# A state-space block between two expert layers: the head of a unit is made in pieces up to two units ahead, the softplus is summed on VectorE, and the products of neighbouring experts are mixed

**Trace summary.** The page is one execution under the profiler, slowest core; times in us unless marked ns, Lnnn a source line. Parts: engine busy times, 40 slices in busy tenths (PEclk is TensorE's granted clock), DMA queues, the critical chain, the costliest instruction groups (busy, mean ns, idle before and its releaser), DMA issues. The chain is left out here.

```text
span 3360.8 us, 35775 instructions
## 1 busy us (share of the span) xinstructions
PE 2329.5 (69%) x8112; PEld 1243.4 (37%) x8112; DVE 2311.3 (69%) x3939; ACT 1660.2 (49%) x2484; POOL 2294.0 (68%) x1493
## 2 busy tenths in 40 slices
PE   2318998057787887877877878878778612279991
PEld 1206776023333332333333333333333212157770
DVE  4522111649999999999999999999999966411114
ACT  2313232356666676676666666766666433223320
POOL 4764656237778778778787787787787747745661
PEclk9999999568899998998999999989999955589995
DMA  8613333724444544444444444444444432033335
GB/s 292 191 41 112 97 101 84 200 84 144 148 157 143 156 154 140 159 148 151 153 153 146 155 147 156 153 143 155 145 155 150 133 98 92 22 81 103 100 95 156
DMA packets 402337, 452.92 MB, mean 135 GB/s; under 512 B 47588, under 2 KB 253088, under 8 KB 399968
## 3 DMA queue, kind: packets, MB, share of 16 engines
q1 hardware_dynamic: 361632, 420.75, 40.8%
q0 software_dynamic: 30720, 24.63, 2.7%
q10 hardware_dynamic: 9856, 6.29, 0.6%
HBM read 375.18 MB, written 88.83 MB: 138 GB/s over the span
## 5 line engine op out<-in xcount | busy, mean ns | idle before, releaser
L1336 POOL TENSOR_TENSOR Hst<-Hst,Cb 128x1024 f32<-128x1024 f32 x512 | 1200.9, 2355 | 397.3 <-DVE Hst L1269 392.8
L1434 PE MATMUL Y_a<-Hst,ident 128*128 128x512 f32 x2048 | 1060.0, 661 | 349.5 <-POOL Hst L1336 349.5
L1269 DVE TENSOR_TENSOR_SCAN Hst<-dA,DBX 128x512 f32<-128x512 f32 x1024 | 1188.3, 1201 | 1.3 <-ACT dA L1204 1.3
L1434 PEld LDWEIGHTS Y_a<-Hst,ident 128*128 128x128 f32 x2048 | 408.3, 208 | 961.7 <-POOL Hst L1336 530.5
L1264 DVE TENSOR_TENSOR DBX<-DTX,Bb 128x512 f32<-128x512 f32 x1024 | 652.7, 684 | 19.0 <-issue 11.7
L1204 ACT ACTIVATE dA<-dt,lt 128x511 f32<-128x511 f32 x1024 | 656.9, 711 | 14.5 <-ACT dblT L1129 13.4
L731 POOL DMA_INDIRECT y_rows<-ye,rows_out x320 | 392.6, 1227 | 305.7 <-DVE ye L712 227.7
L681 ACT ACTIVATE hT<-H,b 128x615 f32<-128x615 f32 x256 | 198.0, 774 | 437.0 <-PE H L656 436.8
L530 POOL DMA_INDIRECT xe_slots<-xn,sidx x256 | 257.4, 1005 | 109.5 <-issue 96.8
L666 PE MATMUL Y<-w,hT 128*128 128x128 f32 (+1 forms) x2560 | 301.5, 277 | 27.8 <-ACT hT L681 27.8
L656 PE MATMUL H<-xeT,w 128*128 128x512 f32 (+1 forms) x1024 | 299.2, 444 | 8.8 <-ACT hT L681 6.8
(11 more groups left out here) (137 smaller groups left out, 2464.1 us busy)
## 6 DMA issues: line engine op xcount, KB each, us to landing
Bb<-bc_rows SPq DMA_DIRECT2D x512, 256.0 KB, 3.7
Cb<-bc_rows SPq DMA_DIRECT2D x512, 256.0 KB, 3.4
w<-in_w SPq DMA_DIRECT2D x128, 256.0 KB, 2.9
xe_slots<-empty SPq DMA_DIRECT2D x10, 1983.4 KB, 24.0
xe<-xe_slots SPq DMA_DIRECT2D x64, 258.0 KB
yk<-y_rows SPq DMA_DIRECT2D x32, 512.0 KB, 6.3
y_rows<-zeros SPq DMA_DIRECT2D x8, 1024.0 KB, 14.5
r_head<-r SPq DMA_DIRECT2D x32, 256.0 KB, 3.7
```

Of the source, the lines that this page charges most:

```text
L1269: v_.tensor_tensor_scan(H[:, n % RH, h, :], dA[:, n % RA, h, :], DBX[:, h, :], 0.0, ALU.mult, ALU.add).then_inc(scanned, 1)
L1336: g_.tensor_tensor(H[:, n % RH], H[:, n % RH], Cb[:, s, :].unsqueeze(1).to_broadcast([P, EH, L]), ALU.mult).then_inc(h_times_c, 1)
L1434: ins = mm(Y[:, h, :], ident[:], H[:, n % RH, h, :], start=False, stop=(n == NST - 1))
```

**Timings so far.**

| engine | busy us | share of the span |
|---|---|---|
| TensorE, products (PE) | 2329.5 | 69% |
| VectorE (DVE) | 2311.3 | 69% |
| GpSimd (POOL) | 2294.0 | 68% |
| ScalarE (ACT) | 1660.2 | 49% |

**Computes.**

```python
x = L0_attn_x                                    # (16, 512, 128) float32, 8192 tokens
x = x + 0.5 * ffn(_layernorm(x), ...)            # 32 experts, two per token
x = x + ssm(_layernorm(x), ...)                  # two state-space layers
x = x + 0.5 * ffn(_layernorm(x), ...)

# ffn: the two best of 32 experts, at most 615 tokens per expert
logits = xt @ gate_w + gate_b
top_w, top_i = jax.lax.top_k(softmax(logits), 2)
he = gelu(einsum('ecd,edf->ecf', xe, w1) + b1)   # D = 128, F = 512
ye = einsum('ecf,efd->ecd', he, w2) + b2

# one state-space layer; D_INNER = 256, D_STATE = 16, D_CONV = 4, DT_RANK = 8
xz = einsum('bld,ed->ble', layernorm(x, w, b), in_w)
xc, z = split(xz, 2)
xc = silu(causal_conv(xc, cw) + cb)
dt, Bm, Cm = split(einsum('ble,re->blr', xc, xp_w), [8, 24])
dt = softplus(einsum('blr,er->ble', dt, dtp_w) + dtp_b)
dA = exp(dt[..., None] * A)
dBu = (dt * xc)[..., None] * Bm[:, :, None, :]
# for every token: h = dA_t * h + dBu_t ; y_t = einsum('ben,bn->be', h, C_t)
y = (ys + xc * Dp) * silu(z)
x = x + einsum('ble,de->bld', y, out_w)
```

**Patch.** In the state-space stage every piece gets a place p from -16 to 31 relative to its own unit: a negative p lies in the unit two before it, 0 to 15 in the unit before, 16 and more in the unit itself. The transpose, one convolution and the normalisation move to negative places, the copy to DTX to p = 20, and the gate of unit u - 1 stands behind state 2 of unit u. Silu reads its products straight from PSUM. The softplus has no mask: VectorE adds Ln, a constant and `rel` into `dt`, which GpSimd did before. Exp and Ln take a table set that holds both. `BY_POOL` is empty, so that the code for states made in another way isn't used.

In the expert layers the second product of expert e - 1 stands between the parts of the first product of expert e, `w2` is loaded later, the routing loops are unrolled, x has four loads in flight and is loaded ahead of the fills. In the first layer the reciprocal root of the variance is made on VectorE by three Newton steps, and no longer on GpSimd.

```diff
+        XA = 4
+        x_loaded = [sem(f"x_loaded{i}") for i in range(XA)]
...
-                per = -(-len(fills) // (NCH - 1))
-                fill_with = {c: fills[(c - 1) * per:c * per] for c in range(1, NCH)}
+                per = -(-(len(fills) - 5) // (NCH - 3))
+                fill_with = {c: fills[5 + (c - 3) * per:5 + (c - 2) * per] for c in range(3, NCH)}
+                fill_with[2] = fills[:5]
...
+                    def load_x(c):
+                        if c >= XA:
+                            own_wait(sp, spare_s, x_seen, c - XA + 1)
+                        sp.dma_start(X[:, c * CT:(c + 1) * CT, :], x_v[c]).then_inc(x_loaded[c % XA], 16)
+                    def load_r(c):
                         if c >= 2:
...
+                            own_wait(sp, spare_s, r_seen, c - 1)
+                        sp.dma_start(R[:, c * CT:(c + 1) * CT, :], r_v[c]).then_inc(r_loaded[c % 2], 16)
+                    if mix is not None:
+                        load_r(0)
+                    load_x(0)
+                    sp.dma_start(gate_w[:], w["gate_w"]).then_inc(gw_loaded, 16)
+                    sp.dma_start(gate_b[:], w["gate_b"].partition_broadcast(P)).then_inc(gb_loaded, 16)
+                    if mix is not None:
+                        sp.dma_start(nw_b[:], nw.partition_broadcast(P)).then_inc(nwb_loaded, 16)
+                        sp.dma_start(nb_b[:], nb.partition_broadcast(P)).then_inc(nwb_loaded, 16)
+                        load_r(1)
+                    for c in range(1, XA):
+                        load_x(c)
+                    if f == 0:
+                        sp.wait_ge(zeros_ready, 3)
+                    for c in range(2, NCH):
+                        if f == 0:
                             for dst, z, src, filled in fill_with[c]:
                                 sp.dma_start(dst[z], src[:]).then_inc(filled, 16)
+                        if mix is not None:
+                            load_r(c)
+                        if c + 2 >= XA and c + 2 < NCH:
+                            load_x(c + 2)
...
+                    def token_scalars(c, j, par):
+                        if not (isinstance(j, int) and j == 0):
+                            own_wait(dve, spare_d, xn_ready, c - 1)
+                        own_wait(dve, spare_d, mv_done, c + 1)
+                        ch = Chain(dve, newton, NEWTON_STEPS * c)
+                        ve, y, q = var_eps[:, par], rstd[:, par], ysq[:, par]
+                        ch.step(v.tensor_scalar(ve, mv[:, par, :, 1], EPS, None, ALU.add))
+                        ch.wait()
+                        ch.step(v.tensor_scalar(half_bits[:, par], ve.bitcast(I32), 1, None, ALU.arith_shift_right))
+                        ch.wait()
+                        ch.step(v.tensor_scalar(guess[:, par], half_bits[:, par], -1.0, float(0x5f3759df),
+                                                ALU.mult, ALU.add))
+                        ch.wait()
+                        for it in range(3):
+                            src = guess[:, par].bitcast(F32) if it == 0 else y
+                            ch.step(v.tensor_tensor(q, src, src, ALU.mult))
+                            ch.wait()
+                            ch.step(v.scalar_tensor_tensor(q, q, -0.5, ve, ALU.mult, ALU.mult))
+                            ch.wait()
+                            ch.step(v.scalar_tensor_tensor(y, q, 1.5, src, ALU.add, ALU.mult))
+                            ch.wait()
+                        ch.step(v.scalar_tensor_tensor(nmr[:, par], mv[:, par, :, 0], -1.0, y, ALU.mult, ALU.mult))
...
+                        ch.wait()
+                        dve.sem_inc(pool_ln, 4)
...
-                            own_wait(sp, spare_s, y_ready, e + 1)
-                            load_w2(sp, e + 2, par)
+                        if within(e, 1) and not (isinstance(e, int) and e == 0):
+                            own_wait(sp, spare_s, y_ready, e)
+                            load_w2(sp, e + 1, 1 - par)
...
+                    def results(e, jj, q, slots):
+                        j, par = pair(jj, q)
+                        if slots[0] == 0:
+                            pe.wait_ge(g_ready, 2 + KF * e + KF)
+                            pe.wait_ge(w2_loaded[par], 16 * j + 16)
+                            pe.wait_ge(y_copied, e + 1)
+                        for s in slots:
+                            at, n = SLOTS[s]
+                            for k in range(KF):
+                                ins = nc.tensor.matmul(Y[0:n, s * D:(s + 1) * D], hT[:, par, k, at:at + n],
+                                                       w2[:, par, k, :], start=(k == 0), stop=(k == KF - 1))
+                        if slots[-1] == NS - 1:
+                            ins.then_inc(y_ready, 1)
+                    BETWEEN = {1: (0, 1), 2: (2, 3), 3: (4,)}
                     def step(e, jj, q):
                         j, par = pair(jj, q)
                         pe.wait_ge(xt_copied, e + 2)
...
                                 ins = nc.tensor.matmul(H[:, k % 2, a:b], w1[:, par, k * P:(k + 1) * P],
                                                        xeT[:, par, a:b], start=True, stop=True)
                             ins.then_inc(h_ready, 1)
...
+                            if k == 2 and within(e, 1):
+                                transposes(e + 1, *after(jj, q))
+                            if k in BETWEEN and not (isinstance(e, int) and e == 0):
+                                results(e - 1, *((jj, q - 1) if q else (jj - 1, RO - 1)), BETWEEN[k])
                     transposes(0, 0, 0)
                     experts(pe.Fori, step)
+                    results(E - 1, E // RO - 1, RO - 1, tuple(range(NS)))
...
+                    def step(e, jj, q):
+                        if within(e, 1):
+                            copy_tokens(e + 1, *after(jj, q))
+                        if not (isinstance(e, int) and e == 0):
+                            add_bias(e - 1, (q - 1) % RO)
...
+    STATS_AT, AGGR_AT, GATE_AT, SUM_AT = -12, -9, 2, 12
+    SCALARS_AT, LOST_AT, DTX_AT = -9, 9, 11
+    NORM_AT, HT_AT, SILU_X_AT, SILU_Z_AT, RESIDUAL_AT, DBL_AT, PARTS_AT, EXP_AT, LN_AT, DTX_COPY_AT = -4, 2, 8, 8, 8, 12, 12, 12, 14, 20
+    XT_AT, CONV0_AT, CONV1_AT, Z0_AT, Z1_AT, PROJECT_AT, XPROJ_AT, DTPROJ_AT = -6, -5, -1, -1, -1, 1, 1, 4
+    BY_POOL = ()
...
     RB, RC, RA, RH = 4, 4, 8, 8
...
-    BANK = (0, 1, 0, 1, 0, 0, 1, 0)
-    MAKE_AT = {0: (3,), 1: (4,), 4: (5,), 6: (6, 7)}
-    PROJECT_AT = 3
-    LOST_AT, MASK_AT, SUM_AT = 10, 11, 12
-    EVICT_AT = {4: (0,), 5: (1, 2), 7: (3,), 8: (4,), 10: (5,), 12: (6, 7)}
...
+    EXP_LN = "natural_log_exp_and_others"
...
+        def start(pieces):
+            for n in range(-NST, NST):
+                pieces(0, 0, n, 0)
+                if n >= 0:
+                    pieces(1, 1, n - NST, 0)
+        def step(u, par, n, layer, pieces):
+            pieces(u, par, n + NST, layer_of(u, layer))
+            pieces(u + 1, 1 - par, n, layer_of(u + 1, layer))
+            if exists(u + 2):
+                pieces(u + 2, par, n - NST, layer_of(u + 2, layer))
...
-                        if n == 6 and more(u):
+                        if n == 0 and exists(u + 2):
                             load_head_residual(u + 2)
...
+                def scale_hT(v, w):
+                    act.wait_ge(xT_made, v + 1)
+                    nc.scalar.activation(hT[:, DC - 1:], HB[:, 0, :], ACT.Identity, bias=W[:, w, OLB:OLB + 1],
+                                         scale=W[:, w, OLW:OLW + 1]).then_inc(hT_ready, 1)
+                def silu_x(v, q, w):
+                    for h in range(EH):
+                        act.wait_ge(conv_made, EH * v + h + 1)
+                        nc.scalar.activation(xc[:, q, h, :], HB[:, 1 - h, :], ACT.Silu,
+                                             bias=W[:, w, OCB + h:OCB + h + 1]).then_inc(x_ready, 1)
+                def silu_z(v, q):
+                    for h in range(EH):
+                        act.wait_ge(z_made, EH * v + h + 1)
+                        if h == 0 and over(v, 2):
+                            act.wait_ge(yb_ready, v - 1)
+                        nc.scalar.activation(zs[:, q, h, :], HB[:, 1 - h, :], ACT.Silu).then_inc(z_ready, 1)
+                def evict_residual(v):
+                    act.wait_ge(out_ready, v + 1)
+                    nc.scalar.copy(r_tail[:].rearrange("p t d -> p (t d)"), HB[:, 0, :]).then_inc(r_ready, 1)
+                def store_bc(v, q):
+                    act.wait_ge(dbl_made, v + 1)
+                    act.wait_ge(bc_stored, 16 * v)
+                    nc.scalar.copy(dblT[:], HB[0:NX, 1, :]).then_inc(dbl_ready, 1)
+                    act.wait_ge(dbl_ready, v + 1)
+                    act.dma_start(bc_dram[q], dblT[RK:NX, :]).then_inc(bc_stored, 16)
+                def softplus_parts(v, w):
+                    act.wait_ge(dt_ready, v)
+                    act.wait_ge(lost_ready, v)
```

(175 more changed lines are left out.)

396 lines of the change are left out of this document (141 added, 255 removed).

**Estimate beforehand.** The prediction took VectorE to set the pace in the state-space stage, with only its idle time to win. Savings of 85 + 25 + 22 + 5 = 137 us gave 3228 us, with a range of 3185 to 3285.

**After the run.** The edit saved 4.1% of the run time.

The kernel after takes 3226.11 us (median of 4 runs, 3221.73 to 3228.14), against 3365.03 us for the kernel before on the same chip (4 runs, 3363.1 to 3366.42). The ratio is 0.9586 (95% interval 0.9569 to 0.9602), 139 us or 4.1% less. The profiled execution took 3221.73 us with a span of 3219.9 us.

What follows compares the result with a forecast made beforehand.

Steps and rivals of the forecast that it cites:

- waits in the state-space stage, first to last scan: VectorE's idle time at gate and mask: both waits close, 3.0 us x 31 units, some 90 us, taken as 85.
- start of the state-space stage: Beginning of the state-space stage: it may lose 5 us of its time.
- experts, both layers: TensorE's idle time before the second product, behind Gelu, goes by mixing the products: 64 x 0.4 = 25 us.
- first routing: GpSimd's scatters start about 10 us earlier with x first; scalars leaving GpSimd give 14 us; taken as 22.
- VectorE as the bound, with a work that stays: State-space stage: VectorE, busy 582.7 of 615 us in ten units, sets the pace; its work stays, idle time can go.
- The waits close because gate and mask stand one state later: State-space stage: gate behind state 2, one step of 3.7 us later, sum behind state 12; both waits should close.
- A sum less on GpSimd lies off the path: State-space stage: one sum less on GpSimd lies off the path; no gain was counted.
- Fewer evictions and table loads on ScalarE lie off the path: State-space stage: ScalarE's fewer evictions and table loads lie off the path; no gain was counted.
- more room: State-space stage: Ln, for which VectorE waited 14.8 us at the mask in ten units, was to have more time.
- The other side, 3470 us: Unit starts: ScalarE misses the 9.7 us after dt, VectorE stalls 7.5 us per unit, 240 us lost; chance of slower 0.05.

**Why the prediction was right.**

The prediction said 3228 us and the kernel took 3226. The direction, the engine that sets the pace and the range were right. That the sum comes within 2 us is luck: the terms erred in both directions, and the central reason under the largest one was wrong.

| term | forecast, us | in the traces before and after, us |
|---|---|---|
| waits in the state-space stage, first to last scan | 85 | 74.6 |
| start of the state-space stage | 5 | 4.7 |
| experts, both layers | 25 | 45.2 |
| first routing | 22 | 15.7 |
| sum | 137 | 140.2 |

**The main cause** is the new order of the state-space stage, and in it that the head of the coming unit (its normalisation, convolutions, projections and softplus) no longer hangs on the gate of the unit before. With that stage alone in the old kernel the time fell by 90 us, to 3274.8. In the old layout the gate, TensorE's first sum, both convolutions, Silu, two projections and the softplus followed each other, and Ln ended 37.8 us behind the gate's start (1346.56 to 1384.32 us), when VectorE was already waiting for it. In the new one the convolutions stand ahead of the gate, Ln ends 30.0 us behind it, and VectorE doesn't wait at the sum once the scans run. Putting the convolutions and the products for z behind the gate again, by four constants, with everything else left, cost 119 us: VectorE then waited 119.3 us at the sum. That is more than the whole stage gave, since the other places stay as they were laid out for the new order. So it is shown that the convolutions' place is needed; how the 90 us divide among it, the lighter ScalarE and the other places is not shown. The second cause is the mixing of the experts' products, 46 us by itself.

**VectorE as the bound, with a work that stays.** Right. The scan took a median of 1202 ns before and 1200 after, and ten units kept VectorE busy 582.7 and 579.9 us. The stage could give only what VectorE stood between the scans, 100.5 us before and 31.1 after; that is 69 of the 74.6 us, and 4.5 us more are in its busy time.

**The waits close because gate and mask stand one state later.** Wrong as the reason, and it was the central step of the sum. With only these two places moved in the old kernel the time didn't change (3363.8 us, ratio 0.9995): the gate's wait between the scans went from 41.4 to 4.5 us, over half of the mask's stayed (30.3 of 47.4 us), and the difference came out at the start of each unit, where VectorE waited for `DTX`, the copy of dt * x in PSUM. And in the new kernel the gate can stand behind state 1 again at no cost that the times show (ratio 0.9588 against 0.9586). The prediction gave Ln "more room" without saying from where; that room, which the convolutions ahead of the gate make, was what counted. The step took a wait to be set by the place of its instruction, where it was set by the chain that led to it. For the mask the place may still be worth up to 13 us, by an estimate from the rows: one state earlier the sum would come 0.4 us before its other input is ready. No run tried it.

**A sum less on GpSimd lies off the path.** Nearly right: with mask and sum as before in the new layout the kernel took 8 us more, with intervals that just overlap, and VectorE stood 10.6 us in 18 units where it hadn't. In the old layout the pass stood in the chain that ended at `DTX`. Why the gate's wait closed was read from the trace, and no run isolates it: VectorE's last scan of a unit ended at 1338.4 us and GpSimd's product with it some 6 us later before, and 2.4 us later after. GpSimd no longer makes the sum there, and makes the norm's scalars earlier.

**Fewer evictions and table loads on ScalarE lie off the path.** Open. ScalarE was busy 1284 us between the scans before and 1120 after. No run takes this part alone; with it in place but the convolutions behind the gate, Ln still ended 39.6 us behind the gate's start.

**The size of this term, 85 us.** The two waits were sized rightly: 88.8 us of them went. But a wait that the sum didn't have grew by 19.4 us. It stands at the back edge of the loop over pairs of units, where VectorE stood 1.1 to 1.3 us before and 2.7 to 4.1 us after. With the stage alone it is 22.9 us in all and not 31.1, and so the stage gave 83.3 us between the scans there and 74.6 in the whole change. One edge, before and then after:

```profile
1339.65 1.30 DVE L1264 TENSOR_TENSOR DBX<-DTX,Bb 128x512 f32<-128x512 f32 x2 [1.24 <-issue]
```

```profile
1274.18 1.30 DVE L1403 TENSOR_TENSOR DBX<-DTX,Bb 128x512 f32<-128x512 f32 x2 [3.02 <-issue]
```

At 1274 us `DTX` had been ready since 1270.0 us. In the kernel with the new stage alone the same loops stood up to 4.9 us per edge in the second layer and not at all in the first, so it isn't the loop's contents. Moving the residual's load away from the edge changed nothing that the times show. The Trainium skill, page "Runtime: NRT & Kernel Launch", section "Instruction fetch mechanics", states that a taken branch to code outside the fetched window stalls the engine until that code is there. That the stalls stand at a taken branch agrees with it, but no trace here shows the fetch; what makes them longer in one build than in another stays open.

**Experts: 25 us.** Right in mechanism, too small: mixing alone gave 46 us. The idle time behind Gelu was sized well, 0.43 us per expert (12.4 / 29). But the experts went from 10.0 to 9.31 us each, and the other 0.26 us (7.6 / 29) lay within what the profile counts as TensorE's busy time. About half of that is in the products of 512 columns, 612 ns against 596; the rest isn't placed. The term that was mis-sized took busy time for work that must stay.

**First routing: 22 us, 10 of them by an earlier start and 14 by the scalars.** Too much. The wait of 24.8 us for x went, as foreseen. But in five profiles of the new routing the first scatter started between 49.1 and 55.6 us, and in four of the old one between 54.0 and 55.1. In the kernel after its rows and slots are ready at 37.1 us, and all that it waits for besides, by the code, are the first five fills: these land no sooner. The last scatter began between 221.5 and 231.7 us, and in the old routing between 237.0 and 239.8, so this part gave 5 to 18 us. The profiled kernel after is at the upper end. No run has this part alone. The stage and the mixing, each alone, add up to 137 of the 139 us; that leaves only 2 us for the routing, mostly because the stage loses more at the loop's edges in the whole change than by itself.

**The other side, 3470 us,** was that with dt ready so late ScalarE would miss the start of the next unit and VectorE stall 7.5 us in each. The chain named there was the nearest one: from dt to the end of the copy to `DTX` ScalarE needed 9.1 us (1322.1 to 1331.2), and VectorE began the unit 1.1 us later (1332.2). It held, and with dt 2.7 us later, by GpSimd's sum, it cost 8 us and not hundreds.

**What to carry to other kernels.**

Moving an instruction didn't close the wait in front of it here; follow the chain behind the wait to where it starts, and take work out from between the two. Where stages are kept in a ring, test the cheapest part of the idea first: two constants in the old kernel showed that the places alone were worth nothing. Where TensorE's stream had breaks, its busy time was longer as well, so closing them gave 20 us where the profile listed 12.4 us of idle time. And check a sum term by term against the two traces: here it was right to 2 us with terms that were wrong by 10 and 20.

**What the runs showed of the hardware.**

- The first instruction behind the back edge of a loop started 1.1 to 1.3 us late on VectorE in one kernel, 2.7 to 4.1 us in another, and 4.0 to 4.9 us in a third, there behind one of two equal loops and not behind the other.
- TensorE's products of 512 columns took 596 ns in an unbroken stream and 612 ns on average with one break of 0.4 us per expert (durations by the profile, which models their ends), both at a granted clock of 1.00, the level of 2.4 GHz.
- A table load on ScalarE took 1283 ns, and the activation behind it started at once: in the kernel before an activation ended at 1381.97 us, the load ran from 1381.99, and Ln started at 1383.29. The Trainium skill, page "ScalarE: Activation LUTs", section "What ACT_TABLE_LOAD costs", gives the same 1283 ns; it adds some 1380 ns of draining, for which this trace has no room on either side of the load.
